# Attention order drawn up from modelled engine times, denominators turned by DMA, no Sqrt in the second norm

## The chip, the cores and the metric

One Trainium2 chip; the program runs on 1 core. The metric is the device time in microseconds (us) of one execution; of several runs the median counts. Engines: PE (TensorE), DVE (VectorE), ACT (ScalarE), POOL (GpSimd), SP (SyncE, which here only issues transfers).

## The reference, cut to what matters

All is fp32. `x` is 4096 rows of 128 columns, `adj` is 4096 x 4096.

```python
x = x + gnn(layernorm(x), adj, neigh_W, lin_W)          # h = (adj @ (f @ neigh_W.T)) / (rowsum(adj) + 1)
u = layernorm(x)
# ffn(u): T = 4096, C = 128, 4 query heads and 2 key/value heads of 32 columns
h = rmsnorm(u, ln1_w)
q, k, v = h @ wq.T, h @ wk.T, h @ wv.T                   # q and k with rotary tables
att = softmax(causal(q @ k.T / sqrt(32)))
u = u + (att @ v) @ wo.T
flat = rmsnorm(u, ln2_w)                                 # v * rsqrt(mean(v * v) + 1e-6) * w
probs = softmax(flat @ router_w.T)                       # 8 experts, the two largest kept
weights = top2(probs) / (sum(top2(probs)) + 1e-9)
x = x + u + sum_e weights[:, e] * (silu(flat @ w1[e].T) * (flat @ w3[e].T)) @ w2[e].T
```

## The kernel before, in words

The 4096 rows are taken as 8 chunks of 512 (`NCH`, `CH`), each of 4 tiles of 128 rows (`TPC`). The program has three stages. The first (to about 327 us) streams `adj` through PE chunk by chunk and makes x1, and begins on the projections and maxima of the first chunks (`EARLY`). The second is the attention. The third routes rows to experts: each row is written twice to DRAM by POOL's indirect DMAs, sorted by expert (`dispatch`, line 680), and a loop of 72 tiles multiplies them.

**The attention.** For chunk c, a *step* is one key tile of 128 keys against the 512 queries of the chunk; chunk c has 4(c+1) steps, 144 in all, of which the last four of each chunk are diagonal (fewer columns, and a mask). A step is four `score` matmuls, one per head (line 1481, mask 1484), into three score banks (`SB`) in turn; ACT's exponential of each (line 780) into one of five probability buffers (`PB`); and `values`, eight small matmuls (line 1360). Two steps make a *pair*: POOL adds the four heads' probabilities of the odd step onto the even step's (`add`, line 673), and PE sums the result over keys with a matrix of ones (`den`, line 1379). A pair listed in `DIRECT` skips the additions, and PE multiplies both steps. Score bank n waits for the exponential n - 3; the exponential of step s waits for the `den` of pair (s - 5) // 2.

**Items.** Between the steps lie items, that share three more banks (`IB`) in turn: the exact row maxima of a later chunk, one `max` per query tile, head and key chunk (PE 1403, mask 1407; DVE 1123), then `mr` and `mt`, which turn the maxima into a row that SP copies under the queries (`maxima`, line 566); the projections `qa`, `qb`, `v`, `kk` of chunk c + 3 while chunk c runs, split by POOL (lines 484 to 488) and copied by SP into stacks with 18 transfers (`stacks`, lines 548 and 555); and for the finished chunk c - 1 the chain behind it: ACT copies the values (787) and the denominators (`evden`, 796) out; DVE inverts the 128 x 512 denominators in four parts, `r0` to `r3` (1104), and multiplies (`yd`, 1109); PE projects (`wo`, 1433), DVE adds (`wa`, 1144); ACT squares (809), DVE sums (1081), ACT takes the root (`fa`, 812), DVE inverts it (1092), ACT scales four tiles (`fn`, 820); PE turns them (`ft`, 1438), ACT copies (`fy`, 825), PE multiplies with the router (`rt`, 1453), DVE shifts (`rl`, 1146 to 1150), ACT exponentiates and makes the second copy (`rx`, 830 and 832); DVE ranks the experts (`rs` starts the generator `route`, line 981, of which each `max` takes a step; `rf` runs the rest, about a dozen steps, at once); PE counts (`cu`, 1443 to 1448), DVE makes slots (`cs`, 1153 to 1162); POOL issues 8 indirect DMAs (`dispatch`, 680). The chain of the last chunk has nothing beside it and leads into the third stage.

**What sets the order.** Lists written out by hand: a quota of items per chunk (`QUOTA`), spread by a cost of PE alone, and a place in steps for each link of the chain (`AFTER_AT`, `AFTER_STRETCH`). The result is one list, `ORDER`, which all engines walk; each takes what is its own, in that order, and waits on semaphores. In it the fourth score of a step precedes `values` of the step before. SP walks a loop of its own (lines 594 to 608): for chunk c `tables(c + 3)`, `stacks(c + 3)`, `maxima(c + 1)`.

Of the kernel before, what the change touches and what calls it, by code (L numbers as in the profile page):

```python
# [6 lines left out]
fp32 = mybir.dt.float32  # L7
# [25 lines left out]
QUOTA = {0: 14, 1: 13, 2: 40, 3: 62, 4: 87, 5: 113}  # L33
PROJ_AT = 0.8
SPREAD = {0: 0.9, 7: 0.9}
FIRST_AT = {1: 4.5}
AFTER_AT = {"r0": 2.2, "r1": 2.5, "r2": 2.8, "r3": 3.1, "yd": 3.4, "wo": 3.8, "sq": 4.2, "sum": 4.8, "fa": 5.0,
            "fn": 5.6, "ft": 6.2, "rt": 6.6, "rx": 7.0, "rs": 7.4, "rf": 8.4, "cu": 8.8}
CONSUMER = {"wo": "wa", "ft": "fy", "rt": "rl", "cu": "cs"}
AFTER_STRETCH = {1: 1.0, 2: 1.1}  # L40
SCORE_COST, MASK_COST, VALUES_COST, DEN_COST = 0.24, 0.12, 1.0, 0.45
# [6 lines left out]
DIRECT = {0: (0,), 7: (15,)}  # L48
DISPATCHES = {2: 2, 3: 2}
# [16 lines left out]
def build(nc, x, adj_t, neigh_w, lin1_t, lin2_t, ln1, ln2, wq_t, wqr_t, wk_t, wv_t, wo_t,  # L66
          router_t, tri_in, w13_t, w2_t, cos_t, sin_t, ident_in, mask_in, before_in, base_in, dest_in, tile_in, pad_in, out):
    ctx = ExitStack()
    with ctx:
# [139 lines left out]
        sqa = sb("sqa", [P, TPC, C])  # L209
        warm = sb("warm", [P, 1])  # L210
# [52 lines left out]
        x_rows = nc.dram_tensor("dispatched_rows", [SPARE + NE * P, ROW], fp32, kind="Internal").ap()  # L263
        x1_rows = nc.dram_tensor("x1_rows", [P, TILES, C], fp32, kind="Internal").ap()
# [24 lines left out]
        s_dv = sem("denominators_evacuated")  # L289
        s_rd = sem("denominators_inverted")  # L290
        s_yd = sem("attention_divided")
        s_sqa = sem("attention_squares")
        s_ss = sem("attention_squares_summed")
# [44 lines left out]

        NORM = ("n1", "n2", "n3", "n4", "hrow")
        DIVIDE = ("r0", "r1", "r2", "r3", "yd")  # L340
        AFTER = DIVIDE + ("wo", "sq", "sum", "fa", "fn", "ft", "rt", "rx", "rs", "rf", "cu")
        PROJECT = ("qa", "qb", "v", "kk")

# [29 lines left out]
        def items_of(c):  # L373

            if c == 0:
                return [("na", NCH - 1), ("nb", NCH - 1)] + [(k, NCH - 1) for k in NORM] + take(QUOTA[c])
            if c == NCH - 1:
                assert not queue
                return [("weights", e) for e in range(NE)]
            got = take(QUOTA[c] if c < NCH - 2 else len(queue))  # L380
            return got

        def after_at(c):

            return [2 + (AFTER_AT[k] - 2) * AFTER_STRETCH.get(c, 1.3) for k in AFTER]

# [4 lines left out]
        direct = {steps_before(c) // 2 + m for c in range(NCH) for m in DIRECT.get(c, ())}  # L391
# [4 lines left out]
        def cost(c, key):  # L396

            lo = max(0, P * (key - TPC * c))
            return SCORE_COST * (CH - lo) / CH + MASK_COST * (key >= TPC * c)

        waiting, turns, pending = [], [], []
        for c in range(NCH):
            its = items_of(c)
            n_keys = TPC * (c + 1)
            total = sum(NH * cost(c, key) + VALUES_COST + DEN_COST / 2 for key in range(n_keys))
            lead = FIRST_AT.get(c, 0.0) * total / n_keys
            due = [lead + (SPREAD.get(c, 0.97) * total - lead) * n / len(its) for n in range(len(its))]
            if 1 <= c and c + 3 < NCH:
                turns += [(steps_before(c) + PROJ_AT + 0.4 * n, k, c + 3) for n, k in enumerate(PROJECT)]
            if c:  # L410
                turns += [(steps_before(c) + at, k, c - 1) for at, k in zip(after_at(c), AFTER)]
            turns.sort(key=lambda turn: turn[0])
            now = 0.0

            def consume():
                if pending:
                    kind, d = pending.pop()
                    ORDER.append((kind, d))
                    if kind == "cs":
                        waiting.extend(("dispatch", d, n) for n in range(2 * TPC))  # L420

            def emit_due(done_keys):
                while due and due[0] <= now:
                    due.pop(0)
                    if its[0][0] == "mr":
                        consume()
                    ORDER.append(its.pop(0))
                    consume()
                while turns and turns[0][0] <= done_keys:
                    consume()  # L430
                    _, kind, d = turns.pop(0)
                    ORDER.append((kind, d))
                    if kind in CONSUMER:
                        pending.append((CONSUMER[kind], d))

            for key in range(n_keys):
                sn = steps_before(c) + key
                for h in range(NH):
                    ORDER.append(("score", sn, h))
                    now += cost(c, key)  # L440
                    emit_due(sn + 0.2 * (h + 1))
                if sn:
                    ORDER.append(("values", sn - 1))
                    if key == 0:
                        ORDER.append(("evacuate", c - 1))
                    now += VALUES_COST
                if sn % 2 and (sn - 1) // 2 not in direct:
                    ORDER += [("add", (sn - 1) // 2, h) for h in range(NH)]
                if sn % 2 == 0 and sn >= 4:
                    m = (sn - 4) // 2  # L450
                    ORDER.append(("den", m))
                    if key == 2:
                        ORDER.append(("evden", c - 1))
                    now += DEN_COST
                emit_due(sn + 1)
                consume()
                for _ in range(DISPATCHES.get(c, 1)):
                    if waiting:
                        ORDER.append(waiting.pop(0))
            ORDER += its  # L460
        assert not turns
        ORDER += waiting
        ORDER += [("values", N_STEPS - 1), ("evacuate", NCH - 1)]
        ORDER += [("den", N_PAIRS - 2), ("den", N_PAIRS - 1), ("evden", NCH - 1)]
        for k in AFTER:
            ORDER.append((k, NCH - 1))
            if k in CONSUMER:
                ORDER.append((CONSUMER[k], NCH - 1))
        ORDER += [("dispatch", NCH - 1, n) for n in range(2 * TPC)]
        NO_BANK = ("score", "values", "add", "den", "evacuate", "evden", "dispatch", "wa", "sq", "sum", "fa",  # L470
                   "fn", "fy", "rl", "rx", "rs", "rf", "cs", "mr",
                   "weights") + NORM[:4] + DIVIDE
# [17 lines left out]

        def first_column(s):

            c = chunk_of(s)
            return max(0, P * (s - steps_before(c) - TPC * c))
# [23 lines left out]
        def _(sp):  # L518
# [131 lines left out]
        def _(pool):  # L650
# [5 lines left out]
            for o in [it for at in sorted(EARLY) for it in EARLY[at]] + ORDER:  # L656
# [9 lines left out]
                if kind == "add":  # L666
# [4 lines left out]
                    if h == 0:  # L671
                        pool.wait_ge(s_pv, even + 1)
                    nc.gpsimd.tensor_tensor(pb[:, even % PB, h, lo:CH], pb[:, even % PB, h, lo:CH],  # L673
                                            pb[:, odd % PB, h, lo:CH], ALU.add).then_inc(s_add, 1)
                if kind == "dispatch":
# [23 lines left out]
        def _(act):  # L699
# [20 lines left out]
            def normalise_x1(ic):  # L720
# [5 lines left out]
                for t in range(TPC):  # L726
                    n = TPC * ic + t
                    nc.scalar.activation(hn[:, t, :], xs[:, n, :], ACT.Identity, bias=nb[:, b, 1, t:t + 1],
                                         scale=rs[:, b, 1, t:t + 1]).then_inc(s_hn, 1)
                for t in range(TPC):  # L730
                    n = TPC * ic + t
                    nc.scalar.activation(us[:, n, :], xs[:, n, :], ACT.Identity, bias=nb[:, b, 0, t:t + 1],
                                         scale=rs[:, b, 0, t:t + 1]).then_inc(s_u, 1)
# [38 lines left out]
            for o in ORDER:  # L772
# [9 lines left out]
                elif o[0] == "evacuate":  # L782
# [5 lines left out]
                    if c == NCH - 1:  # L788

                        nc.scalar.activation(warm[:, 0:1], eps6[:, :], ACT.Sqrt).then_inc(s_warm, 1)  # L790
# [10 lines left out]
                elif o[0] == "n4":  # L801
                    normalise_x1(o[1])
# [3 lines left out]
                elif o[0] == "sq":  # L806
                    c = o[1]
# [845 lines left out]
```

## Time and profile before

| | |
|---|---|
| median of 3 runs | 1212.52 us (1211.99 to 1213.69) |
| the profiled execution's own time | 1213.95 us |
| its span in the profile | 1211.9 us |
| PE, DVE, ACT, POOL busy | 87%, 53%, 41%, 42% of the span |
| mean granted clock of PE | 0.93 |
| `ACT_TABLE_LOAD`s in the attention and its tail | 7 before line 812, 1 at 790, 1 at 830, and those back to the exponential |

The chunks of the attention end, by the copies of line 787, at 339.9, 384.3, 447.9, 524.0, 622.1, 733.2, 859.6 and 972.3 us; the expert loop begins at 1008.2 us. Busy time of PE is modelled: a matmul counts from its start to the end of its pipeline, so two in a row overlap, and the distance between starts is the better measure of what one costs.

### The profile page before, as it was taken

To read this page: it belongs to the slowest core of one execution; us is meant where nothing else is said; L and a number is where in the kernel's file an instruction comes from. 1 tells how busy PE (TensorE), PEld (TensorE's weight loads), DVE (VectorE), ACT (ScalarE), POOL (GpSimd) and SP (SyncE) were. 2 spreads that over 40 slices of the span, in tenths; PEclk is the share of its full clock that TensorE was granted. 3 is DMA by queue.
4 is the path that set the end of the run, shared out by engine and by line. 5 is a ranking of instruction groups with operands and counts; after the bars stand their busy time and mean duration, and the time that the engine had idled before them with its cause. 6 is when DMAs were issued, how large, how long until landed. Compare 5 with 4: busy or idle time off the path is not lost.

```text
span 1211.9 us, 17142 instructions
## 1 busy us (share of the span) xinstructions
PE 1059.7 (87%) x5520; PEld 591.4 (49%) x5521; DVE 641.6 (53%) x1402; ACT 492.0 (41%) x1136; POOL 514.5 (42%) x470
## 2 busy tenths in 40 slices
PE   8999799999888798899898898799788978888891
PEld 4544355555444343344344344344332347888881
DVE  4123354555456566776776775767455044544444
ACT  5110110111454546445456354645466633444440
POOL 1022022000064766674655574476559923433331
PEclk9999999999898889888899898989889999999886
DMA  9867567766220201010040000000000004211116
GB/s 341 315 216 287 218 203 251 265 218 233 105 57 9 68 18 40 27 49 1 12 146 1 8 13 1 1 14 6 1 1 16 3 23 135 59 53 53 53 40 219
DMA packets 45365, 114.48 MB, mean 94 GB/s; under 512 B 8885, under 2 KB 26333, under 8 KB 36573
## 3 DMA queue, kind: packets, MB, share of 16 engines
q1 hardware_dynamic: 39789, 102.41, 25.3%
q0 software_dynamic: 4352, 9.05, 2.2%
q10 hardware_dynamic: 1152, 2.10, 0.5%
q8 instruction: 41, 0.67, 0.2%
q14 instruction: 31, 0.25, 0.1%
HBM read 90.79 MB, written 14.32 MB: 87 GB/s over the span
## 4 chain that ended last, share of the span: by engine, by line
PE 69%; DVE 9%; issue 5%; ACT 5%; DMA 4%; POOL 4%; SPq 3%; ACTq 0%; POOLq 0%
PE ps L1283 16%; PE ps L1403 11%; PE ps L1360 10%; PE ps L1481 9%; PE ps L1544 6%; PE ps L1379 5%; PE ps L1563 4%; DVE mx L1123 3%; ACT pb L780 2%; POOL pb L673 2%; PE ps L1555 2%; DVE rd L1104 2%; POOL dispatched_rows L680 1%; PE ps L1413 1%; SPq L548 1%
## 5 line engine op out<-in xcount | busy, mean ns | idle before, releaser
L1123 DVE TENSOR_REDUCE mx<-ps 128x1 f32<-128x512 f32 (+3 forms) x576 | 348.0, 639 | 236.6 <-PE ps L1403 181.1
L673 POOL TENSOR_TENSOR pb<-pb 128x512 f32<-128x512 f32 (+2 forms) x280 | 323.7, 1185 | 299.6 <-PE ps L1360 298.2
L780 ACT ACTIVATE pb<-ps 128x512 f32<-128x512 f32 (+2 forms) x576 | 286.1, 564 | 291.7 <-PE ps L1481 219.9
L1403 PE MATMUL ps<-kst,qst 96*128 96x512 f32 (+3 forms) x576 | 277.7, 515 | 29.3 <-DVE mx L1123 24.2
L1283 PE MATMUL ps<-ring,xn 128*128 128x512 f32 x512 | 254.8, 607 | 9.5 <-DMA ring<-adj_t 5.7
L1481 PE MATMUL ps<-qst,kst 97*128 97x512 f32 (+2 forms) x576 | 223.5, 443 | 28.4 <-ACT pb L780 24.9
L1403 PEld LDWEIGHTS ps<-kst,qst 96*128 96x128 f32 x576 | 107.8, 198 | 172.5 <-issue 125.0
L1481 PEld LDWEIGHTS ps<-qst,kst 97*128 97x128 f32 x576 | 111.9, 202 | 105.3 <-ACT pb L780 77.0
L1360 PE MATMUL ps<-pb,v 128*32 128x512 f32 (+3 forms) x1152 | 156.2, 617 | 0.0
L1283 PEld LDWEIGHTS ps<-ring,xn 128*128 128x128 f32 x512 | 92.3, 194 | 75.2 <-issue 65.0
L688 POOL DMA_INDIRECT result_rows<-od,pb x72 | 70.3, 977 | 115.3 <-DVE od L1237 112.9
L1544 PE MATMUL ps<-w13h,xtT 128*128 x288 | 79.0, 357 | 18.7 <-issue 16.4
L680 POOL DMA_INDIRECT dispatched_rows<-pay,slot x64 | 62.7, 980 | 71.9 <-DVE slot L1162 57.7
L484 POOL TENSOR_TENSOR rec<-rec 128x512 f32<-128x512 f32 (+1 forms) x16 | 20.2, 1264 | 160.7 <-DVE rec L1135 135.5
L1379 PE MATMUL ps<-pb,one 128*32 128x512 f32 (+3 forms) x592 | 77.2, 599 | 2.1 <-POOL pb L673 2.1
L1216 DVE SCALAR_TENSOR_TENSOR xtT<-ps,ln2s,xtT 128x128 fp32r<-128x128 f32 x72 | 25.3, 351 | 97.0 <-ACT xtT L841 85.8
L1104 DVE RECIPROCAL rd<-rd 128x128 f32<-128x128 f32 x32 | 28.9, 928 | 71.2 <-ACT rd L796 71.2
L841 ACT ACTIVATE xtT<-ps,ln2s 128x128 fp32r<-128x128 f32 x71 | 26.1, 367 | 94.1 <-PE ps L1526 94.1
L1563 PE MATMUL ps<-hT,pb 128*128 (+1 forms) x432 | 62.9, 284 | 0.6 <-DVE od L1237 0.6
L1544 PEld LDWEIGHTS ps<-w13h,xtT 128*128 128x128 f32 x288 | 49.9, 201 | 20.6 <-issue 19.9
L1563 PEld LDWEIGHTS ps<-hT,pb 128*128 128x128 f32 (+1 forms) x432 | 56.4, 199 | 1.1 <-issue 1.0
L1360 PEld LDWEIGHTS ps<-pb,v 128*32 128x32 f32 x1152 | 23.5, 112 | 41.8 <-ACT pb L780 28.4
(173 smaller groups left out, 993.1 us busy)
## 6 DMA issues: line engine op xcount, KB each, us to landing
ring<-adj_t SPq DMA_DIRECT2D x64, 1024.0 KB, 5.2
qst<-hl SPq DMA_DIRECT2D x96, 64.0 KB, 2.0
pb<-dispatched_rows SPq DMA_DIRECT2D x72, 66.0 KB, 1.8
kst<-result_rows SPq DMA_DIRECT2D x8, 512.0 KB, 7.5
kst<-hl SPq DMA_DIRECT2D x48, 64.0 KB, 2.0
w<-w_t SPq DMA_DIRECT2D x1, 2728.0 KB, 10.7
cs<-cos_t SPq DMA_DIRECT2D x8, 256.0 KB, 3.7
cs<-sin_t SPq DMA_DIRECT2D x8, 256.0 KB, 4.5
```

The lines of the kernel that those rows point to most:

```text
L673: nc.gpsimd.tensor_tensor(pb[:, even % PB, h, lo:CH], pb[:, even % PB, h, lo:CH], pb[:, odd % PB, h, lo:CH], ALU.add).then_inc(s_add, 1)
L680: pool.indirect_dma_start(out=x_rows[:, :], out_offset=bass.IndirectOffsetOnAxis(ap=slot[:, r, t:t + 1].bitcast(mybir.dt.uint32), axis=0), ...
L688: pool.indirect_dma_start(out=y_rows[:, :], out_offset=bass.IndirectOffsetOnAxis(ap=xt[:, k, C + 1:C + 2].bitcast(mybir.dt.uint32), axis=0 ...
L780: nc.scalar.activation(pb[:, sn % PB, h, lo:CH], ps[:, n % SB, lo:CH], ACT.Exp, scale=SCALE).then_inc(s_exp, 1)
L1123: nc.vector.reduce_max(mx[:, TPC * h + t, k:k + 1], bank[:, 0:w], X_AXIS).then_inc(free(o), 1)
L1283: last = nc.tensor.matmul(ps[:, 4 * (ic % 2), :], xn[:, j, :], ring[:, jg % RING, q, :], start=(j == 0), stop=(j == TILES - 1))
L1360: last = nc.tensor.matmul(ps[HD * h:HD * h + HD, SB, lo:CH], v1[:, key, h // 2, :], pb[:, s % PB, h, lo:CH], start=(key == 0), stop=(key = ...
L1379: last = nc.tensor.matmul(ps[HD * h:HD * h + HD, SB + 1, lo:CH], one32[:, :], pb[:, s % PB, h, lo:CH], start=(at == 0 and s == each[0]), s ...
L1403: last = nc.tensor.matmul(bank[:, 0:w], qst[0:STACK, c % QS, h, P * t:P * t + P], kst[0:STACK, h // 2, CH * k:CH * k + w], start=True, sto ...
L1481: last = nc.tensor.matmul(o_ps[:, lo:CH], kst[0:MROW + 1, h // 2, P * key:P * key + P], qst[0:MROW + 1, c % QS, h, lo:CH], start=True, sto ...
L1544: last = nc.tensor.matmul(ps[:, 2 + 2 * (k % 2) + j, 0:HID + 1], xtT[:, k % 2, part, :], w[:, bass.ds(e, 1), (HID - 1) * j:(HID - 1) * j + ...
L1563: last = nc.tensor.matmul(ps[:, 7, 0:C], hhT[0:n, k % 2, j, :], w2s[0:n, bass.ds(e, 1), j, :], start=(j == 0), stop=(j == len(KB) - 1))
```

## The change

- `ORDER` is drawn up by a program that keeps, for PE, ACT, DVE and POOL, the time to which each would be busy, from tables of costs per kind (`PE_US`, `DVE_US`, `ACT_US`, `POOL_US`). After each score (`fill`) it puts in: a `den` whose additions are over by the model; the next link of every chain whose predecessor is over and whose engine is not too far ahead; and up to two items of the queue if a bank is free and DVE is not over 1.5 us ahead. There is no quota: maxima are taken as early as the engines allow; those of chunk 4 and later not until 8 us after `kk`. A pair becomes direct when POOL is over 2.7 us behind PE.
- `values` of the step before stands between the third and the fourth score of a step.
- For all chunks but the last, `r0` to `r3` are gone. SP gathers four rows of 512 denominators into a tile of 128 x 16 with four transfers, DVE inverts that (`rc`), SP writes it to DRAM and reads it back, each head's row broadcast to 32 partitions, with four more. In SP's loop this stands after `tables(c + 3)` and ahead of `stacks(c + 3)`; for chunk 0 also behind the store of x1 (2 MB).
- The squares are four instructions that also sum (`accum_out`); the root, its inverse and `sum` become two POOL instructions on 128 x 4, the second a power of -0.5 (`fr`). The warm-up at line 790 loads the exponential.
- `route` has 12 steps placed one by one (`ro`); two of its instructions are gone, two are one.
- `rx` is split (`cp` is the second copy), `n4`, `sq` and `fn` go by single tiles.

```diff
-QUOTA = {0: 14, 1: 13, 2: 40, 3: 62, 4: 87, 5: 113}
-AFTER_AT = {"r0": 2.2, "r1": 2.5, "r2": 2.8, "r3": 3.1, "yd": 3.4, "wo": 3.8, "sq": 4.2, "sum": 4.8, "fa": 5.0,
...
+PE_US = {"score": 0.24, "mask": 0.1, "max": 0.26, "values": 0.88, "den": 0.86, "wo": 0.6, "ft": 0.45, "rt": 0.5, "cu": 0.3,
+         "qa": 0.86, "qb": 0.86, "kk": 0.86, "v": 0.7, "mt": 0.16, "na": 0.6, "nb": 0.6, "hrow": 0.45}
+DVE_US = {"max": 0.66, "mt": 0.3, "mr": 0.3, "qa": 0.7, "qb": 0.7, "kk": 1.4, "na": 1.6, "nb": 1.6, "n1": 2.6, "n3": 0.6,
+          "r": 0.95, "rc": 0.3, "yd": 1.5, "wa": 0.7, "rl": 1.2, "ro": 0.5, "cs": 1.5,
+          "weights": 2.3}
+ACT_US = {"exp": 0.48, "v": 0.5, "evacuate": 0.6, "evden": 0.6, "sq": 0.45, "fa": 1.6, "fn": 0.42, "table": 1.3, "fy": 0.7,
+          "rx": 0.3, "cp": 0.63, "n2": 2.2, "n4": 0.42, "hrow": 0.7}
+POOL_US = {"add": 1.2, "split": 3.2, "fr": 1.2, "dispatch": 1.0}
+HOP, GATHER, SPREAD_OUT = 0.2, 2.6, 5.0
+POOL_LATE, MAX_LEAD, CHAIN_LEAD, STACKED = 2.7, 1.5, 1.8, 8.0
...
+        def fill():
...
+                while dens and end.get(("add", dens[0]), 0.0 if dens[0] in direct else float("inf")) <= busy["PE"]:
+                    add_den(dens.pop(0))
+                for chain in chains:
+                    if chain and may(chain[0]):
+                        emit(chain.pop(0))
+                        placed = True
+                if queue and limit and may_max(queue[0]):
+                    limit -= 1
+                    emit(queue.pop(0))
+                    placed = True
...
+                    if h == 3 and sn:
+                        emit(("values", sn - 1))
...
+                        fill()
+                    emit(("score", sn, h))
+                    fill()
...
+                    if m not in direct and busy["POOL"] > busy["PE"] + POOL_LATE:
+                        direct.add(m)
...
+            def denominators_turned(c):
+
+                sp.wait_ge(s_dv, c + 1)
+                for h in range(NH):
+                    sp.dma_start(dn[HD * h:HD * h + HD, :], rd[HD * h:HD * h + 1, :].rearrange("a (j q) -> a j q", j=HD)
+                                 ).then_inc(s_gat, 16)
+                sp.wait_ge(s_gi, c + 1)
+                sp.dma_start(inv_rows.rearrange("h (j q) -> (h j) q", j=HD), dn[:, :]).then_inc(s_inr, 16)
+                sp.wait_ge(s_inr, 16 * (c + 1))
+                for h in range(NH):
+                    sp.dma_start(rd[HD * h:HD * h + HD, :], inv_rows[h:h + 1, :].broadcast_to([HD, CH])).then_inc(s_rd, 16)
+
             for c in range(1, NCH):
+                if c + 3 < NCH:
+                    tables(c + 3)
+                if c > 1:
+                    denominators_turned(c - 1)
                 if c == 1:
                     await_read(sp, ("nb", NCH - 1))
                     sp.dma_start(x1_rows, xs[:, :, :]).then_inc(s_spill, 16)
+                    denominators_turned(0)
                 if c + 3 < NCH:
-                    tables(c + 3)
                     stacks(c + 3)
...
+                if kind == "fr":
+                    pool.wait_ge(s_sqa, TPC * (c + 1))
...
+                    nc.gpsimd.tensor_scalar(sta[:, 1, :], sta[:, 0, :], 1.0 / C, 1e-6, ALU.mult, ALU.add).then_inc(s_sd, 1)
+                    pool.wait_ge(s_sd, c + 1)
+                    nc.gpsimd.tensor_tensor(sta[:, 2, :], sta[:, 1, :], sta[:, 3, :], ALU.pow).then_inc(s_inv, 1)
...
-                    act.wait_ge(s_ss, o[1] + 1)
-                    nc.scalar.activation(sta[:, 1, :], sta[:, 0, :], ACT.Sqrt, bias=eps6[:, 0:1],
-                                         scale=1.0 / C).then_inc(s_sd, 1)
...
+                    nc.scalar.activation(sqa[:, t, :], us[:, TPC * c + t, :], ACT.Square,
+                                         accum_out=sta[:, 0, t:t + 1]).then_inc(s_sqa, 1)
```

## Rows read from the trace of the kernel before

**Rows 1.** Busy time by stretch: chunks 1 to 5, chunk 6, chunk 7.

```profile
core 0: us, PE busy (x) PEld busy (x) DVE busy (x) ACT busy (x) POOL busy (x), PEclk, DMA share, GB/s
339.90:733.20 393.30, 345.24 (x1938) 166.02 (x1930) 260.77 (x504) 194.66 (x390) 243.80 (x224) 0.91 0.12 35
733.20:859.60 126.40, 111.39 (x622) 52.14 (x622) 84.10 (x151) 63.31 (x126) 74.59 (x64) 0.94 0.02 5
859.60:972.30 112.70, 96.13 (x556) 35.63 (x552) 39.02 (x48) 69.00 (x138) 83.77 (x68) 0.93 0.02 6
```

**Rows 2.** Timeline, chunk 7, a pair that nothing disturbs: start, duration, engine.

```profile
942.85 2.06 ACT L780 ACTIVATE pb<-ps 128x512 f32<-128x512 f32 x4 [0.55 <-PE ps L1481]
943.50 0.50 PE L1481 MATMUL ps<-qst,kst 97*128 97x512 f32 x1 [0.28 <-ACT pb L780]
943.93 1.07 PE L1360 MATMUL ps<-pb,v 128*32 128x512 f32 x8
944.81 1.04 PE L1379 MATMUL ps<-pb,one 128*32 128x512 f32 x8
945.78 0.97 PE L1481 MATMUL ps<-qst,kst 97*128 97x512 f32 x3
...
951.02 1.04 PE L1379 MATMUL ps<-pb,one 128*32 128x512 f32 x8
```

**Rows 3.** Timeline, chunk 7, pairs beside indirect DMAs, and POOL's additions.

```profile
931.16 1.07 PE L1379 MATMUL ps<-pb,one 128*32 128x512 f32 x8 [1.08 <-POOL pb L673]
...
938.58 1.07 PE L1379 MATMUL ps<-pb,one 128*32 128x512 f32 x8 [1.00 <-POOL pb L673]
...
939.70 14.87 POOL L673 TENSOR_TENSOR pb<-pb 128x512 f32<-128x512 f32 x12
```

**Rows 4.** Timeline, chunk 6, around the ranking of the experts.

```profile
781.85 1.06 PE L1360 MATMUL ps<-pb,v 128*32 128x512 f32 x8
...
783.93 1.49 DVE L997 TENSOR_TENSOR cmp<-lg 128x256 f32<-128x256 f32 x1
785.46 0.42 DVE L1000 TENSOR_TENSOR cmp<-cmp,tri 128x256 f32<-128x256 f32 x1
...
789.24 0.80 PE L1403 MATMUL ps<-kst,qst 96*128 96x512 f32 x1 [4.80 <-DVE mx L1123]
...
792.95 1.66 PE L1360 MATMUL ps<-pb,v 128*32 128x512 f32 x8
```

**Rows 5.** Timeline, chunk 6, around the division; then line 1104's group of the page.

```profile
739.13 1.07 PE L1360 MATMUL ps<-pb,v 128*32 128x512 f32 x8
...
750.65 2.05 PE L1433 MATMUL ps<-wos,yT 128*128 128x128 f32 x8 [2.40 <-DVE yT L1109]
...
753.48 1.94 PE L1360 MATMUL ps<-pb,v 128*32 128x512 f32 x8
...
L1104 DVE RECIPROCAL rd<-rd 128x128 f32<-128x128 f32 x32 | 28.9, 928 | 71.2 <-ACT rd L796 71.2
```

**Rows 6.** Timeline, chunk 6, around ACT's root: table load to the next score.

```profile
761.68 1.28 ACT L812 ACT_TABLE_LOAD   x1
...
764.58 2.07 ACT L780 ACTIVATE pb<-ps 128x512 f32<-128x512 f32 x4
765.23 0.49 PE L1481 MATMUL ps<-qst,kst 97*128 97x512 f32 x1 [1.63 <-ACT pb L780]
```

**Rows 7.** SP's queue, one stack of chunk 4; the page's time to landing.

```profile
346.86 7.52 SPq L548 DMA_DIRECT2D qst<-hl  x12
...
qst<-hl SPq DMA_DIRECT2D x96, 64.0 KB, 2.0
```

**Rows 8.** Timeline of the tail; then POOL's shortest addition, from groups by shape.

```profile
982.45 0.30 ACT L812 ACTIVATE sta<-sta,eps 128x4 f32<-128x4 f32 x1 [0.75 <-DVE sta L1081]
...
983.00 1.28 ACT L820 ACTIVATE pay<-us,sta 128x128 f32<-128x128 f32 x4 [0.25 <-DVE sta L1092]
...
988.14 0.18 DVE L987 RECIPROCAL small<-small 128x4 f32<-128x4 f32 x1
...
L673 POOL TENSOR_TENSOR pb<-pb 128x128 f32<-128x128 f32 x28 | 12.6, 477 | 139.8 <-PE ps L1360 138.6 <-ACT pb L780 1.1
```

More of the change, by code:

```diff
@@ L371, in build @@
             early(ic, range(4, 31), take(27))
[L373 to L385, printed above, removed]
         ORDER = []
@@ L390, in build @@
         N_PAIRS = N_STEPS // 2
-        direct = {steps_before(c) // 2 + m for c in range(NCH) for m in DIRECT.get(c, ())}
+        direct = {steps_before(c) // 2 + m for c in range(NCH) for m in LAST_PAIRS.get(c, ())}
         def adds_before(m):
             return sum(k not in direct for k in range(m))
[L396 to L401, printed above, removed]
+        busy = {"PE": 0.0, "ACT": 0.0, "DVE": 0.0, "POOL": 0.0}
@@ new lines, in build, with start_chain, before @@
+        item_at, previous = {}, {}
+        chains, dens, waiting = [], [], []
+        def start_chain(steps, first=None):
+            for a, b in zip(steps, steps[1:]):
+                previous[b] = a
+            previous[steps[0]] = first
+            chains.append(list(steps))
+        def before(o):
+            return end.get(previous.get(o), 0.0) + {"rc": GATHER, "yd": SPREAD_OUT if o[1] < NCH - 1 else HOP}.get(o[0], HOP)
+        ON_DVE = ("wa", "rl", "ro", "n1")
+        ON_ACT = ("sq", "fa", "fn", "rx", "cp", "n2", "n4", "fy", "v")
@@ L402, in build, with add_den @@
+        def add_den(m):
+            emit(("den", m))
+            if m + 1 in {steps_before(c + 1) // 2 for c in range(NCH - 1)}:
+                c = chunk_of(2 * m)
+                emit(("evden", c))
+                start_chain(after(c), ("evden", c))
+        queue += [("weights", e) for e in range(NE)]
         for c in range(NCH):
-            its = items_of(c)
             n_keys = TPC * (c + 1)
-            total = sum(NH * cost(c, key) + VALUES_COST + DEN_COST / 2 for key in range(n_keys))
@@ L406, in build @@
[L406 to L434, printed above, removed]
+            ready_weights[0] = c == NCH - 1
@@ L438, in build @@
                 for h in range(NH):
[L439 to L472, printed above, removed]
+                    if h == 3 and sn:
+                        emit(("values", sn - 1))
+                        if key == 0:
+                            emit(("evacuate", c - 1))
+                        fill()
@@ new lines, in build @@
+        for it in queue:
+            emit(it)
+        emit(("values", N_STEPS - 1))
+        emit(("evacuate", NCH - 1))
+        while dens:
+            add_den(dens.pop(0))
+        emit(("evden", NCH - 1))
+        for chain in chains:
+            for o in chain:
+                emit(o)
+        start_chain(after(NCH - 1), ("evden", NCH - 1))
+        for o in chains.pop():
+            emit(o)
+        NO_BANK = ("score", "values", "add", "den", "evacuate", "evden", "dispatch", "wa", "sq", "fa",
+                   "fr", "fn", "fy", "rl", "rx", "cp", "rc", "ro", "cs", "mr", "weights") + NORM[:4] + DIVIDE
@@ L788, in _ @@
                     if c == NCH - 1:
[L790 removed]
+                        nc.scalar.activation(warm[:, 0:1], eps6[:, :], ACT.Exp).then_inc(s_warm, 1)
                 elif o[0] == "evden":
@@ L1051, in item @@
                 kind, c = o[0], o[1]
-                if kind in ("score", "values", "add", "den", "evacuate", "evden", "dispatch", "wo", "sq", "fa", "ft", "fy",
-                            "rt", "rx", "cu"):
+                if kind in ("score", "values", "add", "den", "evacuate", "evden", "dispatch", "wo", "sq", "fa", "fn", "ft",
+                            "fy", "rt", "rx", "cp", "cu"):
                     return
```

227 lines of the change are left out of this document (172 added, 55 removed).

## The prediction

> **What bounds the kernel now.** First the busy time by stretch, for the attention is where the order rules. The expert loop behind it is not touched. Over chunks 1 to 7 PE is busy 345.2 + 111.4 + 96.1 = 552.8 of 632.4 us, and no other engine is near full: DVE 383.9, ACT 327.0, POOL 402.2 [rows 1]. So PE is the bound, yet "busy" counts the pipeline of each matmul. By distances between starts, in the timeline, `values` costs 0.88, or about 1.0 with a score behind it, a `den` 0.97 (944.81 to 945.78), and a score 0.23 ((0.97 - 0.50) / 2) [rows 2]; I count 0.24, as the change does. A full step is then 4 x 0.24 + 1.0 + 0.97 / 2 = 2.44 us. Chunks 1 to 7 have 112 full steps (273 us), 28 diagonal ones (5/8 of the columns and a mask, I take 1.93: 54), by the quotas some 420 maxima at 0.25 (105), seven chains at about 3.2 us of PE and projections of four chunks at 3.3 (together 33). My estimate of PE's floor is 465 us; 632.4 were taken, so 167 us are stalls and slow clock. The change is an attack on these 167 us. Within 0.2% (2.4 us) a measurement of this kernel cannot be told from no change.
>
> **The change, cause by cause.**
>
> *(a) The fourth score behind `values`.* With no maxima to fill in, chunk 7 repeats: three scores, a wait of 0.28 for a bank, the fourth, `values`; ACT then idles 0.55 until the next score arrives [rows 2]. With `values` between third and fourth the bank is free when asked for, and ACT has its next score ready. An undisturbed pair lasts 951.02 - 944.81 = 6.21 us [rows 2]. Afterwards PE needs 4.9, ACT 8 x 0.52 = 4.1, POOL 4 additions of 14.87 / 12 = 1.24, or 5.0 [rows 3]; I take 5.15. 14 pairs x 1.06 = **-15**. Bounds: 0, if POOL holds every pair, and -18.
>
> *(b) Direct pairs.* Where indirect DMAs stand between the additions a pair lasts 938.58 - 931.16 = 7.42, and PE waits about 1 us for POOL [rows 3]. A direct pair costs PE one more 0.97 and saves POOL 5.0. About six such pairs: **-4** (0 to -7).
>
> *(c) The ranking placed step by step.* In chunk 6 two `values` stand 11.1 us apart (781.85 to 792.95) where 4.1 is usual for a step with four maxima; PE waits 4.80 for DVE, which runs the whole ranking in one go [rows 4]. The same gap is in each chunk (the rows show that of chunk 6): about 7 us in chunks 3 to 6 and 3.6 in 1 and 2, 34 us in all for six chains. The work stays on DVE, less two instructions, so I keep 14 and count **-20** (-8 to -30). Beside this a row speaks against the change: an instruction of 128 x 256 with two operands took 1.49 while POOL was adding and 0.42 once it was done [rows 4]. More densely laid additions mean more of the first kind; the lower bound covers 12 steps x 6 chains with 0.2 more each. The Trainium skill (SBUF — State Buffer, "SBUF: two separate sides") has the rule: a VectorE instruction with two SBUF inputs and a GpSimd one hold a shared port pair in turn, each for its whole length. The trace agrees.
>
> *(d) The division.* Two steps in chunk 6 last 753.48 - 739.13 = 14.4 us instead of 8.2, PE waits 2.40 for `yT`, and the next step still runs at double duration [rows 5]. Six chunks at some 7 us, with the wait of chunk 7, are about 48. Four inversions of 0.93 go from DVE (3.7 us a chunk [rows 5]); a 128 x 16 one remains. I take a little under half: **-22** (-8 to -32).
>
> *(e) No Sqrt.* A load, the root and the load back hold ACT from 761.68 to 764.58, 2.90 us, and PE waited 1.63 for it [rows 6]. Seven times: ACT is freed of 20 us; on PE's path at most 7 x 1.63 = 11; **-8**, since other waits cover part. The Trainium skill (ScalarE: Activation LUTs, "What ACT_TABLE_LOAD costs") gives 2.66 us for each switch, load and drain. By it the two would cost 5.3 and the gain could reach 7 x 4 = 28; the row shows 2.90 with the root in it, and the row decides. In place of root and inverse POOL gets two small instructions. Power is nowhere in the trace; the nearest row is the 128 x 128 addition at 0.48, the far end a full one at 1.24 [rows 3, 8], so 1.0 to 2.5 for both; I take 1.2. They queue behind additions, and four of ACT's scalings, and exponentials behind these, wait for them: half a microsecond a chunk, inside the 8.
>
> *(f) The clock.* The eight matmuls of `values` took 1.07 undisturbed and 1.94 behind the wait for `yT` [rows 2, 5]: the lower of the two clocks, 1.2 GHz. I count 16 of 144 such groups at 1.4 us or more, all but a few right behind the stalls of (c) and (d). Each costs about 2 us of its step, 32 in all. Fewer stalls: **-10** (0 to -20).
>
> *(g) What it adds.* SP issues 12 transfers of a stack in 7.52 us, 0.63 each, landing 2.0 after issue [rows 7]. So four gathers take 4 x 0.63 + 2.0 = 4.5 us where the model has 2.6, and write, landing and four reads 0.63 + 2.0 + 2.5 + 2.0 = 7.1 where it has 5.0. DVE works in order: behind a late `rc` or `yd` stand maxima, and PE waits when its three banks are full. The lateness is 4.0 us a chunk; PE really runs slower than modelled, which gives back half: 7 x 1.7 = **+12** (+4 to +28). SP's own queue: the 18 transfers of `stacks(c + 3)` now stand behind this turning (11.6 us after `evden`), and for chunk 0 behind 2 MB too. They take 11.3 us and could end some 27 us into the chunk, where the model lets the maxima of c + 3 in about 14 us after its start. Only in chunk 1 will the queue have got that far: **+8** (0 to +40 over four chunks). `tables` moves ahead and waits for nothing late; `maxima(c + 1)` is wanted a chunk later.
>
> *(h) The tail.* Four squares with sums take 1.3, as the four scalings at 983.00 do; the sum alone stood on the path for 0.75, the wait at 982.45, and the square is of the same order, so they cancel. Root and inverse were 0.55 (982.45 to 983.00) and become 1.2 and two hops: +0.8 [rows 8]. Two ranking steps of 0.2 go, and a load of 1.28 [rows 6] ahead of the last `evden`, of which some 0.5 lay bare: -0.9. **0** (-1 to +2). The last division is as before.
>
> Sum: -15 - 4 - 20 - 22 - 8 - 10 + 12 + 8 = **-59**; 632 becomes 573, 81% of it PE's floor, against 74% now. The profiled execution took 1213.95, so 1155; the median of the runs is 1.4 lower: **1153**. The bounds do not fall together: a likely range of its own is 1125 to 1185.
>
> **Rivals.**
> *R1: DVE holds it.* Maxima are taken as early as DVE allows, so DVE is full in chunks 1 to 5 (260.8 of 393.3 now [rows 1], plus some 68 moved up from chunk 6), and its blocked instructions [rows 4] run past the model in each chain. Then (c) gives 8, (d) 10, (f) nothing, and (g) stays: -15 - 4 - 8 - 10 - 8 + 20 = -25, **1188**. For: nothing in the model knows the 1.49. Against: 0.66 per maximum is above the measured pitch, and PE keeps it company. Chance 0.18.
> *R2: the turning holds it (slower).* SP is late: 4.0 us each at `rc` and `yd` on PE's path (+28), the stacks 12 us late in four chunks (+48), the 2 MB 10 more, against 79 - 10 gained without the clock: +17, **1230**. It decides from about 11 us lost per chunk. For: 0.63 per issue is not in the model. Against: nobody waits for SP now, and the queue is seldom that far ahead. Chance 0.10.
> *R3: nearly gapless.* Every link fits, PE reaches 90% of its pace: 465 / 0.9 = 517, -116, **1097**. Chance 0.12.
> That the change does not do what it says is small: no other function makes ACT reload, so the loads do go.
>
> **How the numbers follow.** Forecast 0.60, R1 0.18, R3 0.12, R2 0.10. The range runs from between R3 and the forecast to beyond R1: 1112 to 1203; R2 and most of R3 lie outside, 2 in 10. Faster: 0.60 + 0.12 + most of R1, less a share for sizes missed at once: 0.87; within 0.2% 0.03; slower 0.10.
>
> **What would show it.** Right: seven table loads fewer at the root; pairs of chunk 7 near 5.2 us; no 11 us step at the ranking; chunk 7 near 88 us and chunk 6 well under 100, since its maxima are gone; fewer 1.94 groups; PE waiting under 2 us for `yT`. Wrong: PE waits on `kst<-hl` or `qst<-hl` transfers (R2), DVE waits on `dn` or `rd` transfers for over 3 us, maxima as PE's main releaser with DVE above 90% in chunks 2 to 5 (R1), or a busy POOL above 95% in chunk 7.

## The result, and the profile after

The changed kernel took 1163.09 us (median of 4 runs, 1160.68 to 1164.69) against 1212.76: the ratio is 0.9588, 95% interval 0.957 to 0.9607, so 49.7 us faster. Run a second time, beside the kernels of the last group of experiments, it came out at 0.9599 (0.9558 to 0.9641). The prediction said 1153, 10 us too much of a gain, in a range of 1112 to 1203.

Busy time by stretch of the changed kernel, chunks 1 to 7; the stretches are cut, as before, at the copies of the values (line 934 here):

```profile
core 0: us, PE busy (x) PEld busy (x) DVE busy (x) ACT busy (x) POOL busy (x), PEclk, DMA share, GB/s
336.84:379.88 43.04, 37.55 (x225) 18.31 (x225) 21.81 (x40) 22.83 (x58) 18.17 (x21) 0.92 0.19 47
379.88:428.55 48.67, 48.11 (x298) 22.61 (x299) 40.24 (x71) 26.82 (x61) 36.89 (x36) 1.00 0.20 53
428.55:494.89 66.34, 63.68 (x399) 30.84 (x398) 50.83 (x91) 39.20 (x91) 46.22 (x44) 1.00 0.15 39
494.89:583.24 88.35, 81.56 (x475) 37.17 (x473) 63.70 (x119) 45.60 (x99) 64.46 (x60) 0.94 0.16 48
583.24:705.67 122.43, 109.80 (x559) 50.07 (x559) 80.60 (x142) 54.17 (x114) 65.15 (x58) 0.85 0.09 29
705.67:826.21 120.54, 113.60 (x633) 52.83 (x633) 90.41 (x158) 62.34 (x130) 75.02 (x66) 0.94 0.02 8
826.21:924.67 98.46, 92.01 (x541) 33.49 (x545) 32.08 (x37) 67.25 (x142) 82.16 (x65) 0.97 0.02 5
```

By the chunk ends told above for the kernel before and [rows 1], chunk 1 was 44.4, chunk 2 63.6, chunk 3 76.1, chunk 4 98.1, chunk 5 111.1, chunk 6 126.4, chunk 7 112.7. So chunks 2, 3 and 4 gave 14.9, 9.8 and 9.8 us, chunk 7 14.2, chunk 6 5.9, chunk 1 1.4, the stretch before it 3.1. **Chunk 5 lost 11.3.** The tail up to the expert loop is 35.8 us against 35.9, and the loop, which the change does not touch, was 2.4 shorter in this execution. Together 50.2, the difference of the spans. Chunks 2 and 3 now run at full clock throughout (1.00); chunk 5 has the lowest (0.85). `ACT_TABLE_LOAD`s fell from 21 in the whole program to 5, and none is left in chunks 1 to 7.

What PE waited for in the attention (us in total, times, longest), first the kernel before, then the changed one:

```profile
PE ps L1403 <- DVE mx L1123: 24.0, 17, 4.8
PE ps L1481 <- ACT pb L780: 21.6, 34, 2.6
PE ps L1433 <- DVE yT L1109: 15.6, 6, 4.8
PE ps L1443 <- DVE chosen L1009: 5.0, 2, 2.8
PE ps L1443 <- DVE mx L1123: 4.3, 1, 4.3
PE ps L1481 <- DMA qst<-mrow: 2.1, 1, 2.1
```

```profile
PE ps L1617 <- DMA qst<-mrow: 13.3, 3, 4.8
PE ps L1617 <- ACT pb L927: 9.5, 34, 0.3
PE ps L1539 <- DVE mx L1260: 6.9, 2, 6.1
PE ps L1539 <- DMA kst<-hl: 4.4, 1, 4.4
PE ps L1546 <- DVE mred L1234: 1.7, 1, 1.7
PE ps L1574 <- ACT pay L963: 1.3, 1, 1.3
```

The waits of DVE's bursts (24.0 + 4.3 + 5.0), the long ones for ACT (2.6 at most, now 0.3) and that for `yT` are gone or nearly so. Two new ones stand in their place: the row of maxima at the start of chunks 5, 6 and 7, and the stack of keys once. The lines shown sum to 72.6 us before and 37.1 after, so they hold 35.5 of the 44.6 us that chunks 1 to 7 became shorter. (By the cut at the copies, the wait for the row of chunk c lies at the end of the stretch of chunk c - 1.) Groups of eight `values` on 512 columns that ran at the lower clock (over 1.35 us) fell from 14 to 6 of 119.

Pairs of chunk 7, which the forecast wanted at 5.15 us (timeline of the changed kernel):

```profile
861.49 1.04 PE L1515 MATMUL ps<-pb,one 128*32 128x512 f32 x8
...
862.46 0.97 PE L1617 MATMUL ps<-qst,kst 97*128 97x512 f32 x3
...
863.71 0.50 PE L1617 MATMUL ps<-qst,kst 97*128 97x512 f32 x1 [0.28 <-ACT pb L927]
864.14 1.07 PE L1496 MATMUL ps<-pb,v 128*32 128x512 f32 x8
...
867.70 1.04 PE L1515 MATMUL ps<-pb,one 128*32 128x512 f32 x8
...
882.32 1.06 PE L1515 MATMUL ps<-pb,one 128*32 128x512 f32 x8
883.32 0.49 PE L1617 MATMUL ps<-qst,kst 97*128 97x512 f32 x1
883.74 1.07 PE L1496 MATMUL ps<-pb,v 128*32 128x512 f32 x8
...
888.31 1.07 PE L1515 MATMUL ps<-pb,one 128*32 128x512 f32 x8
```

867.70 - 861.49 = 6.21, to the hundredth what it was, with the same wait of 0.28 [rows 2]. Where the plan has put one score between a `den` and `values` (883.32) one of the pair's two waits for a bank is missing, and the pair lasts 888.31 - 882.32 = 5.99. So between nothing and 0.2 us per pair was gained there, not 1.06.

Chunk 5 began like this (timeline; `hT<-w_t` is the second part of the experts' weights, `dn<-rd` the gather of the denominators):

```profile
574.62 2.52 SPq L688 DMA_DIRECT2D qst<-mrow  x4
...
577.66 9.40 SPq L746 DMA_DIRECT2D hT<-w_t  x3
578.35 0.80 PE L1617 MATMUL ps<-qst,kst 97*128 97x512 f32 x1 [4.47 <-DMA qst<-mrow]
...
587.11 3.40 SPq L720 DMA_DIRECT2D dn<-rd  x1
...
595.61 0.25 DVE L1227 RECIPROCAL dn<-dn 128x16 f32<-128x16 f32 x1 [8.49 <-DMA dn<-rd]
...
596.46 0.80 PE L1539 MATMUL ps<-kst,qst 96*128 96x512 f32 x1 [6.09 <-DVE mx L1260]
597.61 1.94 PE L1496 MATMUL ps<-pb,v 128*32 128x512 f32 x8
```

The denominators were copied out at 580.23, but SP was busy issuing the weights until 587.11, and the gathers then landed behind 2.7 MB and more. DVE stood 8.49 us at `rc`; behind it stood the maxima, and PE, whose three banks were full.

Chunk 5 ended with a pile of maxima that the plan had left over (timeline, PE alone):

```profile
685.55 3.40 PE L1539 MATMUL ps<-kst,qst 96*128 96x512 f32 x6
...
689.42 3.79 PE L1539 MATMUL ps<-kst,qst 96*128 96x512 f32 x6
...
693.09 1.90 PE L1539 MATMUL ps<-kst,qst 96*128 96x512 f32 x3
...
700.78 0.79 PE L1617 MATMUL ps<-qst,kst 97*128 97x512 f32 x1 [4.82 <-DMA qst<-mrow]
```

Here PE starts one maximum about every 0.6 us (3.67 for six from 689.42 on), where 0.25 would do: from 685 to 696 DVE is busy 10.81 of 11.00 us and takes them no faster. ACT has no score for 15.55 us. The last `values` of chunk 5 come 20.4 us after those before them, the longest such distance in chunks 1 to 7 (11.1 in the kernel before). In the list of waits the pile does not show, since PE counts as busy in it.

The tail, where root and inverse are now POOL's:

```profile
934.32 0.19 POOL L818 TENSOR_SCALAR sta<-sta 128x4 f32<-128x4 f32 x1 [3.19 <-ACT sqa L956]
934.59 1.04 POOL L820 TENSOR_TENSOR sta<-sta 128x4 f32<-128x4 f32 x1
935.66 1.28 ACT L963 ACTIVATE pay<-us,sta 128x128 f32<-128x128 f32 x4 [1.44 <-POOL sta L820]
```

1.23 us for the two, as taken (1.2), with 0.08 between them.

### The profile page after: what moved, and what is told of

Same layout as the page of the kernel before. It is cut to its first block and busy times, and to the rows that moved or that the text cites. A ratio compares the mean times of both kernels' runs of the same rounds, so it can differ in the third digit from the quotient of the medians.

```text
span 1161.7 us, 17252 instructions
## 1 busy us (share of the span) xinstructions
PE 1049.4 (90%) x5552; PEld 579.7 (50%) x5553; DVE 635.7 (55%) x1349; ACT 477.8 (41%) x1168; POOL 506.7 (44%) x471
## 5 line engine op out<-in xcount | busy, mean ns | idle before, releaser
L811 POOL TENSOR_TENSOR pb<-pb 128x512 f32<-128x512 f32 (+2 forms) x264 | 305.5, 1188 | 278.5 <-PE ps L1496 276.0
L927 ACT ACTIVATE pb<-ps 128x512 f32<-128x512 f32 (+2 forms) x576 | 290.1, 564 | 259.0 <-PE ps L1617 192.8
L1539 PE MATMUL ps<-kst,qst 96*128 96x512 f32 (+3 forms) x576 | 287.9, 528 | 15.3 <-DMA kst<-hl 7.6
L1419 PE MATMUL ps<-ring,xn 128*128 128x512 f32 x512 | 255.5, 608 | 11.3 <-DMA ring<-adj_t 7.1
L1617 PE MATMUL ps<-qst,kst 97*128 97x512 f32 (+2 forms) x576 | 219.1, 432 | 25.5 <-DMA qst<-mrow 13.3
L1617 PEld LDWEIGHTS ps<-qst,kst 97*128 97x128 f32 x576 | 109.2, 198 | 119.7 <-ACT pb L927 84.5
L1496 PE MATMUL ps<-pb,v 128*32 128x512 f32 (+3 forms) x1152 | 149.0, 591 | 0.4 <-ACT pb L927 0.4
L1680 PE MATMUL ps<-w13h,xtT 128*128 x288 | 78.1, 354 | 18.2 <-issue 16.3
L1364 DVE TENSOR_TENSOR pb<-pb,ps 128x341 f32<-128x341 f32 x72 | 36.7, 510 | 1.3 <-ACT pb L992 0.9
```

The costliest lines, as they stand in the source:

```text
L927: nc.scalar.activation(pb[:, sn % PB, h, lo:CH], ps[:, n % SB, lo:CH], ACT.Exp, scale=SCALE).then_inc(s_exp, 1)
L1419: last = nc.tensor.matmul(ps[:, 4 * (ic % 2), :], xn[:, j, :], ring[:, jg % RING, q, :], start=(j == 0), stop=(j == TILES - 1))
L1496: last = nc.tensor.matmul(ps[HD * h:HD * h + HD, SB, lo:CH], v1[:, key, h // 2, :], pb[:, s % PB, h, lo:CH], start=(key == 0), stop=(key = ...
L1539: last = nc.tensor.matmul(bank[:, 0:w], qst[0:STACK, c % QS, h, P * t:P * t + P], kst[0:STACK, h // 2, CH * k:CH * k + w], start=True, sto ...
L1617: last = nc.tensor.matmul(o_ps[:, lo:CH], kst[0:MROW + 1, h // 2, P * key:P * key + P], qst[0:MROW + 1, c % QS, h, lo:CH], start=True, sto ...
L1680: last = nc.tensor.matmul(ps[:, 2 + 2 * (k % 2) + j, 0:HID + 1], xtT[:, k % 2, part, :], w[:, bass.ds(e, 1), (HID - 1) * j:(HID - 1) * j + ...
```

## The experiments

All carry a ratio to the kernel before, measured beside it on the same chip; 0.01 is 12 us. The runs of these groups scattered more than those of the first comparison, so the intervals are about 0.007 wide to each side in the first two groups and 0.004 in the third. The kernel before took 1214.07, 1218.65 and 1213.23 us in the three (the later load of the weights was measured with the second), so lengths of chunks, which are read from one profile of each kernel, compare to a few microseconds only.

### The changed kernel with one part undone

**No turning.** In the finished order each `rc` is replaced by the four inversions.

```diff
+        ORDER = [p for o in ORDER for p in ([("r%d" % k, o[1]) for k in range(4)] if o[0] == "rc" else [o])]
...
-                if c > 1:
-                    denominators_turned(c - 1)
...
-                    denominators_turned(0)
```

> The changed kernel with its order kept, but in every chunk the four DVE inversions in place of the DMA turning; SP's queue is free of it. Theory (DVE time freed by the turning counts): 7 x 3.7 us go back to DVE, +12 us against the changed kernel; but the wait of 8.5 us for the gather behind the load of the experts' weights in chunk 5 goes, with its slow clock, about -12. Net 1158 to 1168 us. Rival (the turning costs more than it frees, since DVE is not the bound in most places): 1145 to 1155, all of it in chunk 5. Other rival (DVE is the bound, turning is what made the gain): above 1178.

Measured: 0.9504 (0.9438 to 0.9571), some 10 us *less* than the changed kernel's 0.9588 and 0.9599; the intervals just overlap, so a gain is likely but not certain. Its chunks 2 to 7 are those of the changed kernel within 0.6 us, but for chunk 5: 111.9 for 122.4. (In the changed kernel's second profile chunk 5 was 118.7, and chunk 1 45.4; here it is 45.0, in the first profile 43.0.) So the turning buys nothing that these profiles show, though it frees 3.5 us of DVE per chunk, and costs 7 to 10 in chunk 5. The first rival holds. PE's wait for the stack of keys in chunk 1 stays, 3.6 us for 4.4, although SP's queue is free of the turning.

**Sqrt back on ACT**, `fr` replaced in the finished order by the root on ACT and the inverse on DVE; the warm-up loads the root.

```diff
+        ORDER = [p for o in ORDER for p in ([("fa", o[1]), ("fi", o[1])] if o[0] == "fr" else [o])]
```

> The changed kernel with its order kept, but root on ACT and inverse on DVE in place of the two POOL instructions, so seven pairs of table loads come back. Theory: +8 us, 1171 (each pair of loads bares 1 to 1.6 us on PE). Rival (loads are covered, or power on POOL with its 1.04 us costs as much as it saves): within 3 us of 1163.

Measured: 0.9653 (0.9581 to 0.9725), +6.5 to 8 us, the size expected, though the interval reaches down to no difference at all. The waits say where: PE's for ACT's exponentials rose from 9.5 us, the longest 0.3, to

```profile
PE ps L1616 <- ACT pb L920: 15.5, 38, 2.7
```

**Fourth score ahead of `values`.**

```diff
-                    if h == 3 and sn:
-                        emit(("values", sn - 1))
...
                     emit(("score", sn, h))
                     fill()
+                    if h == 3 and sn:
+                        emit(("values", sn - 1))
...
```

> The changed kernel, drawn up anew with the fourth score ahead of values as before. Theory: ACT idles some 0.6 us in each step without maxima, pairs of chunk 7 go from about 5.8 back to 6.2 and chunk 7 from 98.5 to 108; whole 1173 to 1178. Rival (POOL's additions set the pair, so the place of values is free): chunk 7 within 2 us of 98.5, whole within 4 of 1163.

Measured: 0.9581 (0.9507 to 0.9655), chunk 7 at 100.6 for 98.5. No difference that this comparison can tell; by the length of chunk 7 some 2 of (a)'s 15 us are there. Its pairs last 6.20 and 6.21, some 6.0, like those of the changed kernel. The reason is plain once seen. The order is a cycle: between two `values` stand four scores, over three banks, wherever in the numbering `values` is put. The fourth after it waits, 0.28 us in the traces of all three orders. Moving it whole changes which head waits.

**Ranking in one go**, all 12 steps at the place of the last, order kept.

```diff
+        ORDER = [p for i, o in enumerate(ORDER) for p in
+                 ([("ro", o[1], n) for n in range(ROUTE_STEPS)] if o[0] == "ro" and i == last_ro[o[1]]
+                  else [] if o[0] == "ro" else [o])]
```

> The changed kernel with its order kept, but the 12 ranking steps of a chunk all at the place of the last. Theory: DVE stands 5 to 6 us at a time and PE waits 4 to 5 us for it in chunks 2 to 6 with slow clock behind: +15 to +20, 1178 to 1183. Rival (the same work on DVE costs the same wherever it lies, because DVE is nearly full there): within 5 us of 1163.

Measured: 0.9845 (0.9774 to 0.9917), about 30 us more, above the 15 to 20 expected (25 by the profile). It is the largest single part. The chunks with maxima pay: chunk 2 +7.5, chunk 4 +10.2, chunk 5 +5.5, chunk 6 +4.9; chunk 7, without maxima, is 98.5 as before. PE's waits for DVE come back:

```profile
PE ps L1543 <- DVE mx L1264: 14.4, 4, 6.2
...
PE ps L1583 <- DVE mx L1264: 8.8, 2, 5.2
```

Of the 14.4, 6.2 are the wait behind the gather, which was there before (6.1). The other line, 1583, is the counting (`cu`), which comes right behind the ranking: put together at the place of the last, the steps also end later. So the edit undoes two things, the spreading and the early start, and no run tells them apart; nor does one place the steps singly in the old order.

### The kernel before with one part done

**`values` third, in the hand-written order.**

```diff
                 for h in range(NH):
+                    if h == 3 and sn:
+                        ORDER.append(("values", sn - 1))
...
                     ORDER.append(("score", sn, h))
```

> The kernel before with one edit: values of the step before between third and fourth score. Theory: chunk 7 from 112.7 to about 100 us, other chunks a little since maxima fill there: 1212 becomes 1195 to 1200. Rival (POOL's additions set the pair): chunk 7 at 108 to 112, whole above 1207.

Measured: 1.0158 (1.008 to 1.0237), slower. Chunk 7 stayed (113.3 for 112.7), though its undisturbed pairs fell from 6.21 to 5.99 (940.09 to 946.08): there too a score stands between `den` and `values`. Chunks 2 and 3 lost 6 us each, against items whose places had been set by hand for the other order; which wait does it I have not separated.

**Power on POOL, at the old place.**

```diff
+                if kind == "fa":
+                    pool.wait_ge(s_ss, c + 1)
...
+                    nc.gpsimd.tensor_tensor(sta[:, 2, :], sta[:, 1, :], sta[:, 3, :], ALU.pow).then_inc(s_inv, 1)
```

> The kernel before with one edit: root and inverse as two POOL instructions at their old place, no table loads. Theory: -8 us, 1204. Rival (POOL's additions stand ahead of the two and ACT's scalings and exponentials wait for them): 1209 to 1218.

Measured: 1.0043 (1.0001 to 1.0086): no gain, against the theory. PE's waits for exponentials fall from 21.6 to 13.0 in chunks 1 to 7, but a new one of 11.0 comes up, since the two instructions queue behind POOL's additions and the scalings and the turn (`ft`) wait for them:

```profile
PE ps L1440 <- ACT pay L824: 11.0, 5, 3.6
```

**Denominators turned, at the old places** of the first inversion and of `yd`; SP's loop is that of the changed kernel.

> The kernel before with one edit: the denominators turned by DMA, at the old place of the first inversion, the product yd at its old place. Theory: without a new order the turning is late (issue 0.5 to 2.5 us, landing 2 us, twice), DVE and PE wait 4 to 5 us more than before in each of seven chunks, less 3.7 us of DVE time: 1215 to 1235. Rival (freed DVE time carries over as it is): 1200.

Measured: 1.0197 (1.0133 to 1.0262), 24 us slower, as the theory had it.

```profile
DVE dn L1127 <- DMA dn<-rd: 47.7, 7, 16.3
...
PE ps L1429 <- DVE mx L1149: 35.3, 12, 4.8
...
PE ps L1459 <- DVE yT L1135: 22.5, 7, 8.5
```

DVE waits in all seven chunks for the gather, 4.8 to 5.7 us in six of them and 16.3 in chunk 7, where it has little else to do. PE's waits for maxima rise from 24.0 to 35.3 and for `yT` from 15.6 to 22.5. This is the mechanism of the slower rival, R2, at `rc` and `yd`. The model's order escapes it by placing `rc` 2.6 us and `yd` 5 us later. It waits at `rc` in two chunks only: in chunk 5 behind the weights' load, and 5.82 us in chunk 7 with no transfer ahead, where no maxima stand behind it.

### Attempts at the new waits, and at the pair

**The weights' load one chunk later.**

```diff
-                if c + 3 == NCH - 1:
+                if c + 3 == NCH:
                     sp.wait_ge(s_item, ITEM[("kk", NCH - 1)] + 1)
```

> The changed kernel with one edit: SP issues the load of the experts' weights one chunk later, behind the turning for chunk 4. Theory: the gather no longer lands 8 us late, chunk 5 (122.4 us, granted clock 0.85) falls by 10 to 14 us: 1149 to 1153. Rival (the slow stretch of chunk 5 comes from the late row of maxima): within 3 us of 1163.

Measured: 0.9528 (0.9458 to 0.9597), 7 us less, with the interval up to the changed kernel's. Chunk 5 fell to 111.4 as expected. But chunk 6 rose from 120.5 to 129.8: I had put the load ahead of the next gather, where DVE now waits 7.9 us for `dn`. The wait went where the load went, which settles its cause and spoils the gain. (Chunk 3 was 71.9 here for 66.3, with nothing edited ahead of it; single profiles on this chip differ by this much, and a chunk's time alone proves little.)

**Rows of maxima ahead of the last step.**

```diff
-            while ("mt", c + 1) in queue:
-                emit(queue.pop(0))
...
+                while key == n_keys - 1 and ("mt", c + 1) in queue:
+                    emit(queue.pop(0))
```

> The changed kernel, drawn up anew with the rest of the next chunk's maxima ahead of the last step instead of behind it, so that the row's transfer runs beside that step. Theory: the three waits of 4.0 to 4.8 us for the row at the starts of chunks 5, 6 and 7 go, and the slow clock behind them: 8 to 14 us less than the changed kernel. Rival (the pile of 8, 20 and 8 maxima is what costs, and it only moves): within 4 us.

Measured: 0.9587 (0.9545 to 0.9628) against 0.9599 for the changed kernel beside it: no difference to be told.

```profile
PE ps L1617 <- DMA qst<-mrow: 1.9, 2, 1.2
```

The waits went from 13.3 to 1.9 us, and chunks 4 to 6 are together 7 us shorter than in the changed kernel's profile beside it (320.4 for 327.6), yet chunk 7 and the stretch up to the end of chunk 0 are longer by 2 and 4. The 8 to 14 us expected did not come; whether a few are won is open. The rival, that the pile of maxima itself costs, is not refuted: the plan leaves 8, 20 and 8 maxima behind the first score of the last steps of chunks 4, 5 and 6, and the edit only moves them. By the rows of chunk 5 above, 16 maxima at 0.60 in place of 0.25 us make 5.6 us there (an estimate).

**`values` in two halves.**

```diff
+                    if h == 1 and sn:
+                        emit(("half", sn - 1))
+                        fill()
                     if h == 3 and sn:
...
-                for h in range(NH):
+                for h in heads:
```

> The changed kernel, drawn up anew with values in two halves, heads 0 and 1 ahead of the second score, heads 2 and 3 ahead of the fourth. Theory (moving values whole only turns the cycle: four scores still follow one another over three banks, and one waits 0.28 us while ACT idles): now at most two stand together, ACT is fed, pairs of chunk 7 go from 6.2 to about 5.2 us, chunk 7 from 98.5 to 88 to 92; whole 8 to 14 us less than the changed kernel. Rival (POOL's additions and the den set the pair): chunk 7 within 2 us of 98.5, whole within 3.

Measured: 1.0578 (1.0534 to 1.0622), 119 us slower than the changed kernel. Both theories fall:

```profile
952.05 1.09 ACT L931 ACTIVATE pb<-ps 128x512 f32<-128x512 f32 x2 [1.42 <-PE ps L1622]
952.12 1.05 PE L1500 MATMUL ps<-pb,v 128*32 128x512 f32 x4
953.10 0.72 PE L1622 MATMUL ps<-qst,kst 97*128 97x512 f32 x2
...
953.75 1.05 PE L1500 MATMUL ps<-pb,v 128*32 128x512 f32 x4
954.73 0.74 PE L1622 MATMUL ps<-qst,kst 97*128 97x512 f32 x2
```

A half, four matmuls for two heads, takes 0.98 us from start to start (952.12 to 953.10), the whole of eight took 1.0 (864.14 to the next score at 865.14). The step becomes 2 x 1.63 us. The bank wait is gone, as intended, and up to 144 x 0.98 = 141 us of PE came in its place.

**The changed kernel again**, and **all together** (halves, earlier rows, no turning):

> The changed kernel itself once more, beside the others of this group on one chip: 0.957 to 0.961 of the kernel before. It is what the others of the group are held against.

> All that helped or should help together: order drawn up by the model, values in halves, rows of maxima earlier, no turning by DMA (inversions on DVE). Theory: the three do not overlap: 10 + 10 + 10 less than the changed kernel, 0.930 to 0.940 of the kernel before. Rival (each fills the same idle time): 0.945 to 0.950.

Measured: 0.9599 (0.9558 to 0.9641) and 1.043 (1.0374 to 1.0486). The second carries the halves' loss; against the halves alone the two other edits give 18 us, 13 of them by the profile in chunks 5 and 6 (132.1 and 143.3 for 139.7 and 146.5) and in chunk 7 (118.9 for 121.0). The lowest ratio measured is that of the kernel without turning, 0.9504.

## Why the prediction was right, point by point

- **PE is the bound, and its stalls are the prize.** Right. PE's busy time hardly moved (552.8 us, now 546.3), its waits did: 632.4 us became 587.8 for the same chunks.
- **(a) -15: wrong, 0 to 2.** The step that failed is "With `values` between third and fourth the bank is free when asked for". I looked at one step instead of the cycle. The pair is 5.99 to 6.21 us for 6.21, and putting the score back changed nothing clear. The 14.2 us of chunk 7 come from its chain: the first four pairs took 38.0 us before and take 25.5 now (to the `values` of the eighth step), the other twelve 74.7 and 73.0. Between the `den` at 866.42 and that at 898.57 of the kernel before three pairs took 32 us.
- **(b) -4: the mechanism was not used.** The plan has no direct pair in chunk 7 but the last, as before; it makes one in each of chunks 1 to 4. The rows were misread too: in the kernel before only two pairs beside indirect DMAs lasted long (7.49 and 7.42), the others 6.2 to 6.4, and not six. In the changed kernel one of eight indirect DMAs lies within the additions, the other seven behind them, and the pair beside it lasts 7.90. All twelve later pairs together gained 1.7 us.
- **(c) -20: right in kind, too small.** Undoing it costs about 30 us, with the slow clock that it brings, part of which I had under (f), and with the later end of the ranking, for which PE's counting waits 10.7 us.
- **(d) -22: right that the wait for `yT` goes (15.6 to 1.3), wrong that DVE's freed time has to do with it.** With the four inversions back in the same order, no wait for `yT` above 1.3 us appears and the kernel is faster. What helped is that `wo` is asked for when `yT` is there; how much of the 22 that is, no run isolates.
- **(e) -8: the right size,** 6.5 to 8 by undoing it, but not clear of noise: the interval is as wide as the effect. It belongs to the order: alone in the old kernel it gave nothing.
- **(f) -10: right in kind,** 8 slow groups fewer of those on 512 columns; at the 2 us I gave each, 16 (an estimate: no run changes the clock alone).
- **(g) +20: twice too much, and wrong in place.** Without the turning the kernel is about 10 us faster. PE waited 4.4 for the stack in chunk 1 (I had 8), but 3.6 of that without the turning too. The lateness in all seven chunks (12) did not come: the model's slack was enough, and only chunks 5 and 7 waited at `rc`. Instead 7 to 10 us fell in chunk 5, behind the load of the weights, which my sum did not name.
- **What was missing:** the row of maxima, for which PE stood 13.3 us, and the piles ahead of it. What the row costs is not shown: 11.4 us of its waits taken away made no difference that could be told. I had "`maxima(c + 1)` is wanted a chunk later" and chunk 6 freed of its maxima. The plan does not run ahead as I took it to: it places 65 maxima in chunk 4, less than the old quota, 112 and 125 in chunks 5 and 6, and leaves piles. So chunk 6 took 120.5, not under 100.
- **(h) 0: right.** 35.8 for 35.9.

The working has small slips that change nothing: 7 x 3.2 + 4 x 3.3 is 35.6, not 33; 4 x 7 + 2 x 3.6 is 35, not 34; half of the lateness of 4.0 is 2.0 a chunk, not 1.7.

R1, DVE as the bound, did not come as a whole: DVE is busy 83% of chunk 2, its fullest, and 66% of chunk 5. But it holds PE for some 11 us in the pile at the end of chunk 5, which a share over the chunk hides. R2 is real as a mechanism (the turning in the old order) but not in this order, although two signs that I had given for it appeared: PE waited for `kst<-hl` (4.4), DVE for `dn` (8.49 and 5.82).

That the sum came out within 10 us is in part luck. (a) was 13 to 15 too much and (b) some 3, and the missing row and piles drew the forecast the same way, by up to 13 and more; (c), (f) and (g) erred the other way, by about 10, 6 and 10. These terms overlap and need not add up. By undoing single parts, the ranking is worth about 30 of the 50 us, the root 7, the place of `values` nothing clear, and the turning costs 10; the rest, over 20 us, is the new places of all else, which no run takes apart.

## What to carry to other kernels

Where one engine is the bound and its queue is in order, look first at bursts on the others: a dozen small instructions of another engine laid one by one and begun earlier, instead of together, were worth more here than all freed engine time. An edit that frees an engine is worth what the order makes of it: the power on POOL and the turning, each put alone into an order written for other times, gave nothing and lost 24 us. A plan that fills gaps must also keep a deadline: what it leaves over piles up at the end, where here DVE set the pace and ACT stood idle. Before counting on a moved instruction, write the cycle down; and for every transfer put on a queue, list the large ones that may be ahead of it.

## What the runs showed of the hardware

Eight matmuls with 32 output columns each, for four heads that write four groups of 32 PSUM partitions, took 1.0 us; four of them, for two heads, took 0.98. The four heads' matmuls run beside each other: in the group at 864.14 four start within 0.02 us and the other four 0.45 later, and in a half two start within 0.01 us and the other two as long after. So splitting them pays twice. An ACT square of 128 columns with accumulation (0.29 us) is followed by a read of 0.18 us (line 956 in the tail, 0.30 from one square's start to the next). The power on 128 x 4 takes POOL 1.04 us, against 0.19 for multiply and add of the same size.
